# One product for both halves of a state, in a sequence mixer with a mixture of experts

### Which function is being tuned?

```python
def step(state, inp):                       # over 256 positions; 256 channels x 16 states
    ut, dtt, bt, ct = inp
    dA = jnp.exp(jnp.clip(dtt[:, :, None] * A, -5.0, 5.0))
    dB = dtt[:, :, None] * bt[:, None, :] * ut[:, :, None]
    state = dA * state + dB + 1e-06
    y = jnp.sum(state * ct[:, None, :], axis=-1) + D * ut
    return (state, y)
...
h = jax.nn.silu(g) * u                      # 8 experts, 2 for each token, and a shared one
...
x = x + mixer(layernorm(x), ...)
x = x + experts(layernorm(x), ...)
```

### What was edited?

The three PSUM banks for the inputs become one tile of three banks. An even unit uses banks 0 and 1, an odd one banks 1 and 2, with its halves the other way round, so that half 1 always lies in the middle bank. One product of 2 x 512 elements over both banks replaces the two products of 512; the C row is broadcast over the halves. The transposes of half 0 now wait for the product of the unit two before, those of half 1 for that of the unit before. The semaphore times_c counts units where it counted halves, and every wait on it is changed to match. In the layer norms the mean is subtracted directly, where it was negated into a tile of its own and added. All fifteen order tables are written anew; t0 and t1 become one t.

```diff
@@ order tables (two of fifteen are shown, cut) @@
 PE_SLOTS = (
-    "G N i0 U h G yb0 i1 h", "U G i0 xnT X i1 X G yb1", "h U X N i0 N u0 i1 v0", "i0 i1 op U X X h N N",
...
+    "N G N h X G X U i0", "X yb0 i1 G h U xnT i0 yb1", "U i1 i0 u0 v0 i1 h N i0", "op U G N U h X i1 h",
...
 DVE_SLOTS = (
-    "stats1 P s0 s1 Q t0 t1 s0 yd0 C", "s1 t0 Q t1 s0 C yd1 s1 Q C", "t0 s0 P t1 t0 s1 s0 C t1 P",
-    "C Q C x1 P P t0 C stats2 Q", "P s1 s0 t1 t0 s1 s0 t1 s1 Q", "P t0 lg Q s0 r t1 r t0 r",
...
+    "C stats1 P s0 s1 t s0 Q C", "yd0 P s1 Q Q t yd1 s0 s1", "t s0 P s1 t s0 C x1 Q", "Q stats2 P C P s1 t s0 P",
+    "s1 C t C s0 Q Q s1 t", "lg s0 s1 P t s0 r Q s1", "r t r r r s0 r P r", "C Q r r P C s1 r r",
...
@@ -453,7 +450,7 @@
-        p_db = [pb(f"p_db{i}", [P, TOK]) for i in range(DB_BANKS)]
+        p_db = pb("p_db", [P, DB_BANKS, TOK])
@@ -489,14 +486,22 @@
+        def place_of_half(j, half):
+
+            return half if j % 2 == 0 else HALVES - 1 - half
+
+        def input_banks(j):
+
+            return p_db[:, j % 2:j % 2 + HALVES]
+
         def input_bank(j, half):
 
-            return p_db[(HALVES * j + half) % DB_BANKS]
+            return p_db[:, j % 2 + place_of_half(j, half)]
@@ -691,17 +696,16 @@
                 pool.tensor_scalar(rs[:], mv[:, :, 1], LN_EPS, 1.0, ALU.add, ALU.mult).then_inc(stepped, 1)
-                pool.tensor_scalar(nm[:], mv[:, :, 0], -1.0, 0.0, ALU.mult, ALU.add).then_inc(stepped, 1)
-                pool.wait_ge(stepped, 3 * g + 2)
+                pool.wait_ge(stepped, 2 * g + 1)
                 pool.tensor_tensor(rs[:], rs[:], neg_half[:], ALU.pow).then_inc(stepped, 1)
-                pool.wait_ge(stepped, 3 * g + 3)
+                pool.wait_ge(stepped, 2 * g + 2)
                 for c in range(CHUNKS):
-                    op = pool.tensor_scalar(dst[:, c], src[:, c], nm[:, c:c + 1], rs[:, c:c + 1],
-                                            ALU.add, ALU.mult)
+                    op = pool.tensor_scalar(dst[:, c], src[:, c], mv[:, c, 0:1], rs[:, c:c + 1],
+                                            ALU.subtract, ALU.mult)
@@ -1040,7 +1044,7 @@
-                at_least(pe, times_c, HALVES * j + half + 1 - DB_BANKS)
+                at_least(pe, times_c, j - 1 + half)
@@ -1051,7 +1055,7 @@
-                pe.wait_ge(times_c, HALVES * (j + 1))
+                pe.wait_ge(times_c, j + 1)
@@ -1059,7 +1063,7 @@
-                                           h[:, j % H_RING, half, t0:t0 + P], ident[:], is_transpose=True,
+                                           h[:, j % H_RING, place_of_half(j, half), t0:t0 + P], ident[:], is_transpose=True,
@@ -1291,19 +1295,18 @@
-            def multiply_states(j, half):
+            def multiply_states(j):
                 if not 0 <= j < UNITS:
                     return
 
-                dve.wait_ge(scan_done, HALVES * j + half + 1)
-                if half == 0:
-                    at_least(dve, y_in_psum, PAIRS * (j - H_RING + 1))
-                    dve.wait_ge(c_loaded[j % C_RING], 16 * (j // C_RING + 1))
-                dve.tensor_tensor(h[:, j % H_RING, half], input_bank(j, half)[:], c_wide[:, j % C_RING], ALU.mult
-                                  ).then_inc(times_c, 1)
+                dve.wait_ge(scan_done, HALVES * (j + 1))
+                at_least(dve, y_in_psum, PAIRS * (j - H_RING + 1))
+                dve.wait_ge(c_loaded[j % C_RING], 16 * (j // C_RING + 1))
+                dve.tensor_tensor(h[:, j % H_RING], input_banks(j), c_wide[:, j % C_RING].rearrange(
+                    "p (o t) -> p o t", o=1).broadcast_to([P, HALVES, TOK]), ALU.mult).then_inc(times_c, 1)
```

More of the change, by code:

```diff
@@ L70 @@
 PE_SLOTS = (
[4 rows of a table removed]
[4 rows of a table added]
 DVE_SLOTS = (
[5 rows of a table removed]
[4 rows of a table added]
 ACT_SLOTS = (
[3 rows of a table removed]
[3 rows of a table added]
 POOL_SLOTS = (
-    "d C c C c", "ln1 S c d d", "S gate0 gate1 c c", "d d C S S", "c d ln2 C C", "C C c d c", "d S c S d",
-    "C d S c S", "clip0 S c C S", "C d d C d", "c c S C S", "S clip1 d C c", "w0 w1 c C S", "c C S S d", "C d")
+    "C d c ln1 c", "S S c gate0 C", "d gate1 C S c", "c d d S d", "c d ln2 c c", "C d S S S", "S d c C C",
+    "C S C S C", "S d c d d", "C c clip0 C c", "S w0 clip1 c d", "c d w1 C C", "S C C S S", "c S d d c", "d C")
@@ L88 @@
 SP_SLOTS = (
-    "c W T c W T", "W W W O W O", "c c c Y c T", "T O c O W Y", "Y W Y c T T", "W Y T c T O", "Y c O T c c",
-    "W O Y Y O Y", "T Y W T W Y", "xl T W cs c c", "O O O c T Y", "T W T O Y W", "O W Y Y c O", "O Y O T")
+    "W xl T W c W", "O W W c W Y", "c O Y c Y O", "Y c c c W T", "T W c Y Y T", "Y T W T O c", "T T c c Y O",
+    "c T W T O W", "T T c W cs T", "Y Y O Y O T", "c W c O c O", "O Y O Y Y O", "W O W O W Y", "O T T Y")
 PE_FIRST = (
[4 rows of a table removed]
[4 rows of a table added]
 DVE_FIRST = (
[3 rows of a table removed]
[3 rows of a table added]
 ACT_FIRST = (
[3 rows of a table removed]
[3 rows of a table added]
 POOL_FIRST = (
-    "c d S c S", "S c S d c", "d c S d S", "S c c d S", "d c S c d", "S c d d c", "clip0 c d d d", "S S w0 clip1 c",
@@ L107 @@
-    "c d w1 d c", "d S S d S", "c S")
+    "c c c d S", "d S clip0 d d", "w0 S S d S", "c d S S d", "d S c c d", "d c c d clip1", "c d S S c", "c S d S S",
+    "d S c c w1", "S c d c c", "S d")
 SP_FIRST = (
-    "c c c W W cs W", "T Y W c O Y Y", "Y T W T Y O O", "Y T O W xl c c", "O T O O T c W", "W O O W O W Y",
-    "W W T Y c O Y", "T T T W c T c", "c Y Y Y c Y W", "T c T c O c O", "W O c W T T Y", "O Y T Y O")
+    "O O Y O c T W", "Y O O c c c Y", "xl Y W T T c O", "Y c W c T O T", "W c c Y T W cs", "c c O O W T Y",
@@ L111 @@
+    "T W W T W T O", "c Y c O W T T", "c W W T Y Y Y", "Y T W c W W Y", "Y O Y Y O O W", "O O T T c")
 PE_LAST = (
-    "X h U X N", "U G yb0 X yb1", "N G op G xn2T", "X U X G N", "U logit N G U", "X N G U rank", "N U N X G",
-    "U X N G G", "X N G U U", "X N X G U", "U N X G U", "X X N N G", "X N U G N", "X U N G U", "G")
+    "h X G N yb0", "yb1 U op U G", "N X X G xn2T", "N logit U X U", "G rank N X U", "G X N U G", "N X G N U",
+    "U G X N U", "X N X G G", "X G U N G", "N U X N U", "U G X N G", "N X G U N", "G U N X X", "U")
@@ L114 @@
 DVE_LAST = (
-    "yd0 C C yd1 C s0", "Q C P x1 C P", "C stats2 C Q P lg", "r P r Q r r", "r r r C r r", "r C s1 r r r",
-    "Q r r Q r r", "r P Q Q P r", "P Q r r r r", "r Q r r P r", "r r C P Q P", "Q C P P P C", "Q C P Q C P",
-    "C Q Q P C Q")
+    "s0 yd0 Q yd1 P x1", "stats2 lg C r Q r", "r Q r r s1 r", "C r r C C P", "r C r r r r", "r r P r C r",
+    "r r r r r r", "r C Q r r r", "P P r Q Q Q", "r P P P C Q", "C P C P P Q", "P C Q Q C Q", "Q C C P Q P",
+    "C Q P Q P C")
 ACT_LAST = (
-    "X e0 Y e1 V", "xn2T E V X X", "E X V X E", "Y V sig V E", "E E Y X V", "E Y V Y Y", "X Y E X E", "V Y Y E E",
@@ L120 @@
-    "V V X Y X", "E V X V Y", "X E X Y X", "Y E Y V V", "V X E Y X", "E V Y")
+    "e0 E Y e1 X", "E V X V Y", "V Y X E xn2T", "sig X V X E", "V E Y Y X", "Y E V V E", "X Y X V E", "X E X X V",
+    "V Y V E V", "X E Y E Y", "Y X V X Y", "X E Y V V", "E V Y E Y", "X E Y")
 POOL_LAST = (
-    "S S gate0", "gate1 C C", "S C C", "C S ln2", "S S S", "C S S", "C C S", "S S C", "C C C", "C S C", "S S C",
-    "C S")
+    "C S C", "C gate0 gate1", "S S ln2", "C S C", "S S C", "S C C", "C S S", "S S C", "S C S", "C C S", "C S S",
@@ L124 @@
+    "C C")
 SP_LAST = (
-    "T W T", "W O T", "T O W", "T O W", "O W O", "O W T", "W T T", "W O T", "T O W", "O O O", "T W W", "W T W",
-    "O W W", "O T T", "T O O", "O W T")
+    "W T O", "W T W", "T W T", "W O O", "T O W", "O W W", "T T O", "O T T", "W W O", "T O T", "W O T", "T O O",
+    "T W W", "T O O", "W W O", "T W O")
 MISC_STAGE = {"xnT": 1, "u0": 1, "u1": 1, "dt0": 1, "dt1": 1, "bc": 1, "z0": 1, "z1": 1,
@@ L397, in build @@
         rs1 = sb("rs1", [P, CHUNKS])
-        nm1 = sb("nm1", [P, CHUNKS])
         xn = sb("xn", [P, CHUNKS, DM])
@@ L416, in build @@
         rs2 = sb("rs2", [P, CHUNKS])
-        nm2 = sb("nm2", [P, CHUNKS])
         xn2 = sb("xn2", [P, 4, CHUNKS, DM])
@@ L490, in down_bank @@
         def down_bank(at):
-            into = p_gu[0][:].rearrange("p f t -> p (f t)") if ORDER[at][0] < TAIL else p_db[2][:]
+            into = p_gu[0][:].rearrange("p f t -> p (f t)") if ORDER[at][0] < TAIL else p_db[:, 2]
             return into.rearrange("p (c d) -> p c d", c=4)
+        def place_of_half(j, half):
+            return half if j % 2 == 0 else HALVES - 1 - half
+        def input_banks(j):
+            return p_db[:, j % 2:j % 2 + HALVES]
         def input_bank(j, half):
-            return p_db[(HALVES * j + half) % DB_BANKS]
-        gu_banks = [p_gu, [p_db[i][:].rearrange("p (f t) -> p f t", f=2) for i in range(2)], p_y]
+            return p_db[:, j % 2 + place_of_half(j, half)]
+        gu_banks = [p_gu, [p_db[:, i].rearrange("p (f t) -> p f t", f=2) for i in range(2)], p_y]
```

(45 more changed lines are left out.)

### Where does the old version spend its time?

How to read it: one execution, slowest core, us unless ns; L and a number is a source line. 1 busy time by engine, 2 the same in 40 slices (tenths; PEclk the granted TensorE clock), 3 DMA queues, 4 the chain that set the end, 5 groups by cost and what they waited for, 6 DMA issues and landing times.

```text
span 1366.4 us, 26561 instructions
## 1 busy us (share of the span) xinstructions
PE 1198.6 (88%) x8725; PEld 1028.6 (75%) x8725; DVE 1099.8 (80%) x1788; ACT 910.8 (67%) x1446; POOL 845.9 (62%) x1370
## 2 busy tenths in 40 slices
PE   7879897999899999999899999999899987866673
PEld 4567676798778787788778788788878787866662
DVE  1899999999979899899978899799979887942332
ACT  4786676787767687687777687687877776622221
POOL 4456456745677747766677647776577745652334
PEclk9999999999999999999999999999999998987997
DMA  6232222455445562556445562466436654645562
GB/s 206 65 85 71 76 65 89 139 185 172 141 139 161 180 176 83 156 183 181 139 143 148 175 185 83 134 206 168 155 94 196 190 173 133 182 145 173 183 214 80
DMA packets 149594, 199.90 MB, mean 146 GB/s; under 512 B 14288, under 2 KB 87888, under 8 KB 149456
## 3 DMA queue, kind: packets, MB, share of 16 engines
q1 hardware_dynamic: 136368, 178.96, 44.0%
q0 software_dynamic: 8192, 16.79, 3.9%
q10 hardware_dynamic: 4896, 2.43, 0.6%
HBM read 169.48 MB, written 28.64 MB: 145 GB/s over the span
## 4 chain that ended last, share of the span: by engine, by line
PE 59%; DVE 17%; issue 8%; another core or an unknown queue 6%; POOL 5%; ACT 3%; DMA 1%; POOLq 0%; ACTq 0%; SPq 0%; DVEq 0%
PE p_db L1045 12%; PE p_y L1061 10%; DVE p_db L1294 8%; PE p_misc L1070 7%; PE p_gu L1212 6%; DVE h L1305 5%; PE p_gu L1221 5%; PE p_gu L1233 5%; PE p_misc L1107 2%; PE p_misc L1160 2%; DVE hm L1416 2%; POOL dBT L763 1%; PE p_misc L1175 1%; PE p_misc L1092 1%
## 5 line engine op out<-in xcount | busy, mean ns | idle before, releaser
L1294 DVE TENSOR_TENSOR_SCAN p_db<-dA,p_db 128x512 f32<-128x512 f32 x512 | 615.4, 1214 | 88.8 <-PE p_db L1045 62.3
L763 POOL TENSOR_SCALAR dBT<-wT,bcT 128x256 f32<-128x256 f32 x704 | 337.6, 480 | 210.2 <-ACT dA L889 62.1
L1045 PE MATMUL p_db<-ident,dBT 128*128 128x128 f32 x2048 | 306.9, 280 | 62.5 <-DVE h L1305 50.7
L889 ACT ACTIVATE dA<-dt_sb,A_sb 128x510 f32<-128x510 f32 x512 | 332.5, 710 | 22.2 <-DVE p_db L1294 21.1
L1305 DVE TENSOR_TENSOR h<-p_db,c_wide 128x512 f32<-128x512 f32 x512 | 337.1, 675 | 7.7 <-issue 6.4
L1045 PEld LDWEIGHTS p_db<-ident,dBT 128*128 128x128 f32 x2048 | 242.4, 144 | 128.2 <-issue 108.4
L1061 PE MATMUL p_y<-ident,h 128*128 128x128 f32 x2048 | 270.9, 276 | 2.1 <-DVE h L1305 1.1
L1061 PEld LDWEIGHTS p_y<-ident,h 128*128 128x128 f32 x2048 | 236.3, 142 | 14.4 <-issue 11.2
L796 POOL DMA_INDIRECT xs_dram<-xn,slot x128 | 126.2, 986 | 121.8 <-DVE slot L1401 86.6
L810 POOL DMA_INDIRECT ysel<-ys_dram,slot x128 | 123.0, 961 | 70.9 <-issue 37.6
L950 ACT ACTIVATE dBT<-wT,eps,bcT 128x256 f32<-128x256 f32 x320 | 165.3, 591 | 0.0
(11 more groups left out here) (215 smaller groups left out, 1509.7 us busy)
## 6 DMA issues: line engine op xcount, KB each, us to landing
c_wide<-rows_dram SPq DMA_DIRECT2D x256, 256.0 KB
wring<-w_moe_dram SPq DMA_DIRECT2D x169, 384.0 KB
xt<-xs_dram SPq DMA_DIRECT2D x41, 256.0 KB
ys_dram<-yo SPq DMA_DIRECT2D x34, 256.0 KB
dA<-w_moe_dram SPq DMA_DIRECT2D x12, 384.0 KB, 4.2
x_sb<-x_dram SPq DMA_DIRECT2D x16, 256.0 KB, 5.1
out_dram<-x SPq DMA_DIRECT2D x15, 256.0 KB, 4.5
xs_dram<-ysel SPq DMA_DIRECT2D x4, 512.0 KB, 5.9
```

The source lines that it names most:

```text
L763: op = pool.tensor_scalar(dBT[:, j % DBT_RING, c], wT[:, g % 2, c], bcT[:, g % 2, 0, c, n:n + 1], STATE_EPS, ALU.mult, ALU.add)
L889: act.activation(dst[:, :, 1:], src[:, :, 1:], ACT.Exp, scale=A_sb[:, half, n:n + 1]).then_inc(exp_done, 1)
L1045: mm = pe.transpose(input_bank(j, half)[:, c * P:(c + 1) * P], dBT[:, j % DBT_RING, c, half * P:(half + 1) * P], ident[:])
L1294: dve.tensor_tensor_scan(input_bank(j, half)[:], dA[:, j % DA_RING, half], input_bank(j, half)[:], 0.0, ALU.mult, ALU.add).then_inc(scan_d ...
```

### How long did it take before?

| | before |
|---|---|
| median of three runs | 1371.4 us (1370.44 to 1378.46) |
| the profiled execution's own time | 1368.12 us |
| its span in the profile | 1366.4 us |
| TensorE matmul busy | 1198.6 us (88%) |
| VectorE busy | 1099.8 us (80%) |
| ScalarE busy | 910.8 us (67%) |
| GpSimd busy | 845.9 us (62%) |
| chain that ended last | TensorE 59%, VectorE 17%, issue 8% |

### What happened to the run time?

New time over old: 1.0161, so slower.

The changed kernel takes 1389.97 us, median of ten runs (1385.53 to 1399.35), against 1369.02 us for the kernel before (ten runs, 1361.99 to 1378.46). The ratio is 1.0161, 95% interval 1.0125 to 1.0197: slower by 1.6%, 21 us. The profiled execution took 1389.11 us, its span is 1387.4 us.

A forecast was written before the change was run, and what follows sets the result against it. VectorE and TensorE, running nearly level, were taken to bound the kernel; 4.5 us from the first stretch and another 4.5 us, a third of the remaining 13.5 us, sum to 9 us, so 1362 us, range 1336 to 1393 us.

The forecast's parts named there:

- several microseconds either way: New order of the pieces in the engines' queues: can move the time by several microseconds either way, which widens the range.
- VectorE's time counts in full in that stretch: From 50 to 300 us VectorE is busy for 246.34 of 250 us; about 64 states there should give 4.5 us.
- its way to the slower side: Shared bank: late transposes or TensorE waiting, 0.15 us a state, 38 us lost, about 1391 us; slower by over 1% 0.28.
- the old cover: Between a product and the transposes of half 1, VectorE had two scans and two products before, one 1214 ns scan after.
- The saving of 0.07 us a state: VectorE product: two cost 1.18 us in pitch, one about 1.11 us; 18 us over 256 states if all counted.
- off the path: Layer norms on GpSimd: one small instruction less in each norm, counted as off the path.

### Why was the prediction wrong?

The main cause of the measured loss is the new order of the pieces in the engines' queues. With nothing but the new tables the kernel before became slower by 1.09% (0.53 to 1.64%) on a first chip and by 1.34% (0.68 to 2.0%) on a second one, where the whole change cost 1.84%. The prediction gave the order several microseconds either way and put it only into the range; it cost 15 to 18 us. That is the step that failed: the order was treated as noise around a saving, and it is the largest term that the runs show in the changed kernel. On the second chip eleven of the sixteen groups, from the fifth on, took 863.5 us in the new order against 842.0 us, with 11.7 us more of TensorE idle time and 9.8 us more of busy time for about as many matmuls, while the clock stood at half speed for 54.6 us instead of 30.7 us. On the first chip the new order took 843.5 us for these groups, and 843.5 us again with the shared bank and the one product added to it. Which pieces of the order are misplaced stays open.

The order is not the whole loss. On the second chip the whole change lost 14.0 us in those eleven groups, of 28.4 us in all. The first four groups took there 258.1 us before, 251.5 us in the new order alone and 265.2 us with the whole change. So there the order alone gained 6.6 us, and the product, the shared bank and the norm together cost 13.7 us. The prediction said that VectorE's time counts in full in that stretch and that the change saves 4.5 us of it. VectorE was indeed busy for most of it, but between the new order alone and the whole change its busy time rose by only 2.6 us; the other 11.1 us are VectorE's waiting, for which the prediction's sum had no term.

The order can't be left out, though. The one product in the old order, at the place where the second of the two stood, took 1721.7 us, 26% more, since TensorE waited 350.6 us for products; in the whole change the same wait is 45.5 us, and 44.0 us before, on the same chip. The prediction saw this coupling, as its way to the slower side, and priced it at 38 us. The time that it gave for that way, 1391 us, is close to the measured 1390 us by luck: the transposes do not come late in the changed kernel. The coupling is paid for by the order that avoids it. That an order exists which covers the shared bank and loses nothing was neither shown nor excluded. The prediction also read the old cover too high: between the product that frees a bank and the scan that needs it for half 1, VectorE had one scan and one product in 95 of 255 states of the kernel before and two of each in only 32.

The saving of 0.07 us a state was the prediction's main gain, and where VectorE is nearly always busy it came out as a loss of the same size: a state takes 3.50 us of VectorE where it took 3.43 us. The product was sized well enough (1.14 us from start to start; 1.11 us were forecast, and two took 1.18 us). The missed term is the instruction in front. A scan that is followed by an instruction which does not need it passes on after 1.13 us (149.07 to 150.20 us); the merged product needs the second scan, stands right behind it in 184 of 256 states, and starts 0.03 us after its end, 1.25 us after its start. The Trainium skill, in "VectorE: DVE Perf Modes", section "The DRAIN you can't avoid", states that eight copies with a semaphore after each took as long as eight with one after the last, so that the semaphore cost nothing extra there. No run here repeats that; a product that waits for the scan right in front of it is another case, and for it the trace shows the 0.12 us between the two numbers above. As a cause of the 21 us it is small: with the product split in two again the kernel was no faster (ratio 1.0201, against 1.0161 and 1.0184 for the whole change, measured elsewhere).

The norm was called off the path, with one small GpSimd instruction less; that step failed too. The four instructions that subtract take 787 ns each instead of 443 ns, 38 us more of GpSimd over 32 norms. Put alone into the kernel before, the subtraction cost 1.27% (0.77 to 1.77%), as much as the order by itself on the same chip (1.09%) within the intervals; taken out of the changed kernel, it left the ratio at 1.014 (1.008 to 1.020). It is this last number that sets the order above the norm in the changed kernel. The effects do not add: 1.1 to 1.3% for the order and 1.3% for the norm, each alone, and 1.6 to 1.8% for everything together. That a wait which one of them opens hides the other's would explain it and was not shown.

### What carries over to other kernels?

Price a merged instruction from start to start in its new neighbourhood, with the instruction it now waits for directly in front of it, and not by its own duration. Where static queues of several engines are written anew along with a small change, run the new order with the old instructions by itself: here it was the largest term, and one transposition and the addition that reads it, moved by two places each, came with over 1% more. A change that takes slack out of a ring of buffers should be priced together with the order that it forces, not beside it.

### What did the runs show of the hardware?

- On GpSimd a tensor_scalar on 128x128 fp32 with two operands per partition takes 443 ns with add and multiply and 785 to 787 ns with subtract and multiply; for the subtraction it made no difference whether the mean lay in a dense tile (785 ns) or between the variances (787 ns).
- A VectorE product that needs the 128x512 scan right before it starts about 0.12 us later than one that doesn't (1.25 against 1.13 us after the scan's start).
- TensorE's granted clock fell to half for 3.4 us right behind a standstill of 2.54 us, in a stretch in which it was otherwise busy; eight transposes took 1.91 us in it. The Trainium skill, in "TensorE: Matmul & The Clock Gate", section "Part 1: The HAM clock gate (the "warmup" mystery)", states that the clock is lowered when the array has been idle and raised when it is busy again; in these rows it fell behind a standstill and rose while TensorE was busy without a pause. A long standstill is not needed, though: in the kernel before, on the same chip, the clock fell to half at 566.0 us, after TensorE had been busy for 2.50 of 3.50 us, and stood there for 6.8 us.

```profile
562.50:566.00 3.50, 2.50 (x17) 1.96 (x16) 2.40 (x3) 0.28 (x1) 2.90 (x6) 1.00 0.99 366
566.00:572.80 6.80, 5.53 (x17) 4.20 (x18) 6.77 (x9) 3.21 (x4) 3.82 (x7) 0.50 0.21 65
```
